# Attention and ternary feed-forward layer: the last heads, the ternary weights and the later stacks without their DMAs and waits

**Profile.** The page is one execution under the profiler, slowest core; times in us unless marked ns, Lnnn a source line. Parts: engine busy times, 40 slices in busy tenths (PEclk is TensorE's granted clock), DMA queues, the critical chain, the costliest instruction groups (busy, mean ns, idle before and its releaser), DMA issues.

```text
span 358.6 us, 7094 instructions; the slowest of 8 cores (355.1 to 358.6 us)
## 1 busy us (share of the span) xinstructions
PE 326.6 (91%) x2747; PEld 193.8 (54%) x2747; DVE 288.7 (81%) x640; ACT 230.7 (64%) x422; POOL 40.9 (11%) x61
## 2 busy tenths in 40 slices
PE   6398999999999999999999999999999699395995
PEld 2388885654454454434544454345455356295985
DVE  2969967999999999999999999975965934535673
ACT  6584435810568878888898888888655476431380
POOL 5000000000022112000100020011560112101000
PEclk9679999999999999999999999999999899978998
DMA  6959999996100000000001014002742000000101
GB/s 149 208 96 113 132 132 136 128 126 144 38 5 5 31 32 24 12 32 3 3 2 32 2 32 130 3 3 64 192 138 81 3 0 12 21 0 3 58 0 58
DMA packets 18097, 21.36 MB, mean 60 GB/s; under 512 B 5748, under 2 KB 11732, under 8 KB 17904
## 3 DMA queue, kind: packets, MB, share of 16 engines
q1 hardware_dynamic: 17992, 20.89, 29.9%
q10 hardware_dynamic: 72, 0.03, 0.0%
HBM read 10.44 MB, written 3.06 MB: 38 GB/s over the span
## 4 chain that ended last, share of the span: by engine, by line
PE 66%; DVE 18%; DMA 7%; issue 4%; ACT 2%; SPq 1%; POOL 0%; POOLq 0%; DVEq 0%; ACTq 0%
PE ps_acc L1584 21%; PE ps_s L1557 16%; PE ps_m L1541 9%; DVE sums_masked L1332 5%; DMA qs<-q_marks_scr 4%; PE ps_acc L1862 2%; DMA x<-in_x 2%; PE ps_acc L405 2%; PE ps_s L231 1%; PE ps_s L232 1%; PE ps_s L233 1%; DVE maxes L1325 1%; PE ps_m L1616 1%; PE ps_s L1511 1%; PE ps_m L1613 1%
## 5 line engine op out<-in xcount | busy, mean ns | idle before, releaser
L1249 ACT ACTIVATE probs<-ps_s 128x512 f32<-128x512 f32 x288 | 155.8, 596 | 49.8 <-PE ps_s L1557 46.0
L1325 DVE TENSOR_REDUCE maxes<-ps_m 128x2 f32<-128x1024 f32 x80 | 96.7, 1220 | 4.0 <-PE ps_m L1541 3.5
L1584 PE MATMUL ps_acc<-probs,vs 128*32 128x256 f32 (+1 forms) x1280 | 92.1, 370 | 1.3 <-ACT acc_sb L1284 0.9
L1557 PE MATMUL ps_s<-qs,ks 58*128 58x512 f32 (+3 forms) x384 | 75.8, 413 | 0.0
L1332 DVE CUSTOM_DVE_ANT_0 sums_masked<-ps_m,window 128x512 f32<-128x512 f32 (+1 forms) x128 | 73.3, 620 | 2.2 <-PE ps_m L1541 0.4
L1541 PE MATMUL ps_m<-ks,qs 56*128 56x512 f32 (+3 forms) x416 | 65.0, 354 | 2.9 <-DVE maxes L1332 1.2
L1557 PEld LDWEIGHTS ps_s<-qs,ks 58*128 58x128 f32 x384 | 35.7, 185 | 52.3 <-ACT probs L1249 45.2
L1584 PEld LDWEIGHTS ps_acc<-probs,vs 128*32 128x32 f32 x1280 | 26.8, 108 | 37.8 <-issue 23.5
L1215 POOL TENSOR_SCALAR_AFFINE_SELECT probs<-probs 128x512 f32<-128x512 f32 x32 | 19.9, 635 | 234.8 <-ACT probs L1249 234.8
L1541 PEld LDWEIGHTS ps_m<-ks,qs 56*128 56x128 f32 x416 | 36.9, 186 | 15.8 <-DVE maxes L1332 6.3
L405 PE MATMUL ps_acc<-w_o 128*128 128x512 f32 x52 | 20.7, 461 | 0.0
(11 more groups left out here) (149 smaller groups left out, 414.2 us busy)
## 6 DMA issues: line engine op xcount, KB each, us to landing
ks<-parts SPq DMA_DIRECT2D x36, 128.0 KB, 13.6
qs<-parts SPq DMA_DIRECT2D x18, 128.0 KB, 10.3
x<-in_x SPq DMA_DIRECT2D x4, 512.0 KB, 9.8
o_scr<-acc_sb SPq DMA_DIRECT2D x7, 256.0 KB, 2.3
ks<-k_marks_scr SPq DMA_DIRECT2D x4, 320.0 KB
latent<-in_L_ffn_w_fc SPq DMA_DIRECT2D x1, 1024.0 KB, 5.4
mx<-in_x SPq DMA_DIRECT2D x2, 512.0 KB, 8.2
latent<-in_L_ffn_w_proj SPq DMA_DIRECT2D x1, 1024.0 KB, 4.7
```

The source lines that it names most:

```text
L1249: act.activation(probs[:, s % RING, bank], ps_s[:, use % BANKS], ACT.Exp).then_inc(ring_taken, 1)
L1325: last = dve.tensor_reduce(most[:, :, p, t, spot], ps_m[:, 2 * slot:2 * slot + 2], AX.X, ALU.max)
L1557: last = pe.matmul(ps_s[:, place, col:col + width], stacks.k[rows, stacks.at(u, p), j * P:(j + 1) * P], stacks.q[c][rows, stacks.at(u, p), ...
L1584: last = pe.matmul(ps_acc[h * VW:(h + 1) * VW, q0 + a - col:q0 + b - col], vs[:, j, GH * u + h], probs[:, s % RING, h, a:b], start=(s in T ...
```

**Timings so far.**

- Time, median of 3 runs: 361.59 us (360.04 to 361.98)
- Time of the profiled execution: 360.31 us
- Its span on the slowest core: 358.6 us
- Spans of all cores: 355.1 to 358.6 us
- TensorE matmuls busy: 326.6 us, 91%
- VectorE busy: 288.7 us, 81%
- ScalarE busy: 230.7 us, 64%
- GpSimd busy: 40.9 us, 11%
- Chain that ended last: PE 66%, DVE 18%, DMA 7%, issue 4%

**Computes.**

```python
x = x + attention(layernorm(x))          # causal, softmax(q k^T / 4) v, then W_proj and b_proj
x = x + feed_forward(layernorm(x))

def bitlinear(x, w):                     # ternary weights, one scale for each output row
    scale = clip(mean(abs(w), axis=1), 1e-5)
    return x @ (clip(round(w / scale), -1, 1) * scale).T

def feed_forward(x):
    h = bitlinear(x, w_fc) + gate * (x @ v.T @ fast_b.T @ u.T)
    r = maximum(h, 0)
    return bitlinear(r * r, w_proj)
```

**Change tried.** The last task's heads are transposed on TensorE with their sums, divided and multiplied by VectorE, and transposed back to the partitions where `project` reads them; the DMAs for it go. All stacks of the later groups are made by turns, in 24 opening items instead of 12, with half a fill for each item in place of one or two, and their copies take one instruction instead of two; the marks are loaded after the turns and are awaited by chunk. The ternary form of the projection comes before both residuals of the first chunk. Of eight squares GpSimd takes three and VectorE five, where VectorE took six and ScalarE two.

```diff
-TURNS = (1 + SHARERS) * GH
+TURNS_FIRST, TURNS = (1 + SHARERS) * GH, NCH * (1 + SHARERS) * GH
...
+W2_ORDER = (2, 3, 0, 1)
...
-    "load_proj": LATE + 9, "proj_bounds": LATE + 17, "proj_ternary": LATE + 17,
-    **{("form_w2", n): LATE + 21 + n for n in range(KH // 2)}, "turn_scales": LATE + 25,
-    "load_second": 2 * TASK_END[-2] + 11, "scale_second": 2 * NS + 1, "split_second": 2 * NS + 2,
+    "load_proj": LATE + 9, "proj_bounds": LATE + 16, "proj_ternary": LATE + 16,
+    **{("form_w2", n): LATE + 20 + n for n in range(KH // 2)}, "turn_scales": LATE + 24,
+    "load_second": 2 * TASK_END[-2] + 11, "scale_second": 2 * NS - 5, "split_second": 2 * NS + 1,
...
-    **{("project", n): LATE + 15 + n for n in range(2)}, "vary_first": LATE + 16, "norm_first": LATE + 17,
+    **{("project", n): LATE + 15 + n for n in range(2)}, "vary_first": LATE + 18, "norm_first": LATE + 21,
...
-TURNED = [(load, y) for load in LOADS[3:6] for y in range(GH)]
+TURNED = [(load, y) for load in LOADS[3:6] + LOADS[9:12] for y in range(GH)]
...
-DVE_SQUARES = 6
-INVERTED, LOWERED, RESIDUAL = 1, 5, 7
-SPLIT, PROJECTED = 4, (5, 6)
+DVE_SQUARES, POOL_SQUARES = (0, 2, 4, 6, 7), (1, 3, 5)
+INVERTED, LOWERED, RESIDUAL = 3, 5, 7
+TURNED_LAST, TURNED_BACK = 1, 3
+SPLIT, PROJECTED = 3, (5, 6)
...
-            load_q_marks(sp, scr, sh.early, 1, sh.early_marks)
+            load_q_marks(sp, scr, sh.early, 1, sh.second_marks)
...
-            load_k_marks(sp, scr, sh.later, sh.late_marks)
+            load_stacks(sp, sh, LOADS[8])
             for c in range(NCH):
+
+                sp.wait_ge(ring_taken, turned_uses(c))
+                load_k_marks(sp, scr, sh.later, sh.late_marks, slice(OWN * c, OWN * (c + 1)))
                 load_q_marks(sp, scr, sh.later, c, sh.late_marks)
-            for load in LOADS[8:12]:
-                load_stacks(sp, sh, load)
...
-                for r in range(2):
-                    rows = slice(ROW * r, ROW * r + TERMS)
-                    dst = sh.later.q[c][rows, y] if what == "q" else sh.later.k[rows, y, c * CH:(c + 1) * CH]
-                    last = act.copy(dst, ps_s[rows, use % BANKS])
-                last.then_inc(ring_taken, 1)
+                rows = slice(0, ROW + TERMS)
+                dst = sh.later.q[c][rows, y] if what == "q" else sh.later.k[rows, y, c * CH:(c + 1) * CH]
+                act.copy(dst, ps_s[rows, use % BANKS]).then_inc(ring_taken, 1)
...
-                elif what == "other" and x[0] == "project":
-                    residual(dve, lead, lead.x[0], lead.x1[0], 0, x[1])
+                    copy_low(dve, lead.o_t, lead.o_in[1], lead.o_copied, lead.o_split, KD + 1, [1], slice(0, ROW))
                 elif x == "vary_first":
+                    for i in range(2):
+                        residual(dve, lead, lead.x[0], lead.x1[0], 0, i)
                     lead.norm.variance(dve, 0)
...
-                        fill(pe, keep["w_o"], ps_acc[:], 1 if x < TURNS else ITEM_FILLS if x + 1 < OPENING else LAST_FILLS)
+                        fill(pe, keep["w_o"], ps_acc[:], x % 2 if x < TURNS else ITEM_FILLS if x + 1 < OPENING else LAST_FILLS)
...
-            spread_last(sp, last_acc, last_sums, lead.last_spread)
-            load_last(sp, last_acc, o_in[1], lead.last_loaded)
-
-            sp.wait_ge(lead.last_inverted, 1)
-            store_last(sp, scr, last_recip, lead.last_stored)
-
-            sp.wait_ge(lead.last_stored, 16)
-            repeat_last(sp, scr, r_in[1], lead.last_loaded)
...
+                    pool.wait_ge(relu_done, KH * n + m + 1)
+                    if n > 0:
+
+                        pool.wait_ge(low_done, KH * (n - 1) + m + 1)
+                    pool.tensor_tensor(square[:, m], relu[:, m], relu[:, m], ALU.mult).then_inc(pool_squared, 1)
...
+            def invert_last():
+
+
+                dve.wait_ge(lead.last_turned, 1)
+                turned_heads = lead.ps_m[:, 0].rearrange("p (y e) -> p y e", e=VW)
+                dve.reciprocal(last_recip[:], turned_heads[:, :, HD]).then_inc(lead.last_inverted, 1)
+
+                dve.wait_ge(lead.last_inverted, 1)
+                dve.tensor_tensor(last_o[:].rearrange("p t (h d) -> p (t h) d", d=HD), turned_heads[:, :, 0:HD],
+                                  last_recip[:].rearrange("p (y o) -> p y o", o=1).to_broadcast([P, TT * GH, HD]),
+                                  ALU.mult).then_inc(lead.last_scaled, 1)
...
-                        copy_low(dve, o_t, o_in[1], o_copied, o_split, KD, [1])
+                        copy_low(dve, o_t, lead.ps_m, o_copied, o_split, KD + 2, [1], slice(ROW, P))
...
-                        copy_high(act, o_t, o_in[1], o_scaled, o_copied, KD, [1])
-                    if m >= DVE_SQUARES:
-                        if n > 0:
-
-                            act.wait_ge(low_done, KH * (n - 1) + m + 1)
-                        act.activation(square[:, m], relu[:, m], ACT.Square).then_inc(act_squared, 1)
+                        copy_high(act, o_t, lead.ps_m, lead.last_back, o_copied, 0, [1], slice(ROW, P))
...
+            def turn_last():
+
+
+                pe.wait_ge(lead.acc_copied, 2 * len(TASKS))
+                last_acc = lead.acc_sb[(len(TASKS) - 1) % 2]
+                for tt in range(TT):
+                    last = pe.transpose(lead.ps_m[:, 0, tt * P:(tt + 1) * P], last_acc[:, tt * P:(tt + 1) * P], keep["ident"][:])
+                last.then_inc(lead.last_turned, 1)
+
+            def turn_back():
+
+
+                pe.wait_ge(lead.last_scaled, 1)
+                for tt in range(TT):
+                    last = pe.matmul(lead.ps_m[ROW:P, 1, tt * P:(tt + 1) * P], last_o[:, tt], keep["ident"][:], start=True, stop=True,
+                                     skip_group_check=True)
+                last.then_inc(lead.last_back, 1)
...
+                    if n == 0 and m == TURNED_LAST:
+                        turn_last()
+                    if n == 0 and m == TURNED_BACK:
+                        turn_back()
                     if n == 0 and m in PROJECTED:
                         project(pe, lead, keep["w_o"], 1, PROJECTED.index(m))
```

More of the change, by code:

```diff
@@ L209, with turned_uses @@
 RING_USES = {event: i for i, event in enumerate(event for event in plan() if event[0] in ("bank", "rows", "turn"))}
+def turned_uses(c):
+    return RING_USES["turn", (TURNS_FIRST if c == 0 else TURNS) - 1] + 1
 def banks_taken(s):
@@ L290, in __init__ @@
         self.xb_done = t.sem("xb_done")
-        self.last_stored = t.sem("last_stored")
-        self.last_spread, self.last_loaded, self.last_inverted = t.sem("last_spread"), t.sem("last_loaded"), t.sem("last_inverted")
+        self.last_turned, self.last_inverted, self.last_scaled = t.sem("last_turned"), t.sem("last_inverted"), t.sem("last_scaled")
+        self.last_back = t.sem("last_back")
         self.turned, self.turned_copied, self.turned_split = t.sem("turned"), t.sem("turned_copied"), t.sem("turned_split")
@@ L356 @@
 SECOND_LOADS = KD * PAIRS - 1 + KD
[L359 to L385, removed]
 def load_x(sp, io, dst, loaded, n):
@@ L391, in load_x, with scale_o @@
     sp.dma_start(dst[:], x_dram[SHARERS * n]).then_inc(loaded, 16)
-def scale_o(pool, o_in, r_in, loaded, count, scaled, tiles=range(KD)):
+def scale_o(pool, o_in, r_in, loaded, count, scaled, tiles=range(KD), rows=slice(0, P)):
     pool.wait_ge(loaded, 16 * count)
     for k in tiles:
-        pool.tensor_tensor(o_in[:, k], o_in[:, k], r_in[:, k], ALU.mult).then_inc(scaled, 1)
+        pool.tensor_tensor(o_in[rows, k], o_in[rows, k], r_in[rows, k], ALU.mult).then_inc(scaled, 1)
 def fill(pe, w_o, bank, count):
@@ L460, in project @@
     ps_o = lead.ps_m[:, i]
-    pe.wait_ge(lead.o_split, KD * (n + 1))
+    pe.wait_ge(lead.o_split, KD * (n + 1) + n)
     if n > 0:
@@ L625, in normalise, with copy_high, copy_low @@
         return last
[L628 to L641, removed]
+def copy_high(act, dst, banks, ready, copied, first, tiles=range(KD), rows=slice(0, P)):
+    for i, k in enumerate(tiles):
+        act.wait_ge(ready, first + i + 1)
+        act.copy(dst[rows, 0, k], banks[rows, k]).then_inc(copied, 1)
+def copy_low(dve, dst, banks, copied, done, first, tiles=range(KD), rows=slice(0, P)):
+    for i, k in enumerate(tiles):
+        dve.wait_ge(copied, first + i + 1)
+        dve.tensor_tensor(dst[rows, 1, k], banks[rows, k], dst[rows, 0, k].bitcast(F32), ALU.subtract).then_inc(done, 1)
 class Stacks:
@@ L683, in __init__ @@
         self.vs_set, self.marks_out, self.maxes_set = t.sem("vs_set"), t.sem("marks_out"), t.sem("maxes_set")
-        self.early_marks, self.late_marks = t.sem("early_marks"), t.sem("late_marks")
-        self.stack_in = {stack: t.sem(f"stack_in{stack[0]}_{stack[1][0]}") for stack in sorted({stack_of(load) for load in LOADS if load not in LOADS[3:6]})}
+        self.early_marks, self.second_marks, self.late_marks = t.sem("early_marks"), t.sem("second_marks"), t.sem("late_marks")
```

(79 more changed lines are left out.)

**Forecast.** The prediction took TensorE to bound the kernel in most stretches. Last heads 5.9, ternary form 4.2 and opening 1.9 us sum to 12.0 us: 361.6 less 12.0 is 349.6 us, range 346.0 to 353.0.

**After the run.** The kernel now needs 3.0% less time.

The changed kernel takes 351.0 us (median of 4 runs; before 361.66 us beside it, median of 4), a ratio of 0.9699 with a 95% interval of 0.9664 to 0.9734. Its profiled execution took 350.97 us.

A forecast was written before the change was run, and what follows sets the result against it.

The forecast's parts named there:

- the ternary form: First chunk's projection: with the ternary form ahead of residuals and variance, TensorE's 3.57 us wait and slow start go; 4.2 us.
- the last heads: First chunk's feed-forward stage: DMA wait and lower clock go, 8.5 us; less new work and waits, about 5.9 us gained.
- the opening: Opening items: no wait for second-chunk marks, and twelve items at VectorE's rate; together 1.9 us, perhaps less.
- the lower clock behind the wait: Ternary form: TensorE's slow start after the 3.57 us wait goes too; put at 0.6 us within the 4.2 us.
- The lower clock: Last heads: 6 us of projection and first layer at clock 0.50 would take 3 us at the full clock.
- The new matmuls on TensorE: Last heads: four transposes and four matmuls are added on TensorE, costing about 1 us.
- two short waits of some 0.8 us each: Last heads: TensorE waits twice because VectorE's division stands behind its squares; some 0.8 us each.
- The wait of 0.87 us for the marks: Opening: the first item's wait for second-chunk marks, no longer needed, goes; 0.87 us.
- the twelve added turns: Opening: the added turns were to fit beneath VectorE's rate, at no cost.
- Half of the fills: Opening: with half the fills gone, twelve items run at VectorE's 1.23 us instead of 1.33; 0.1 us each.
- The strongest rival: GpSimd's and VectorE's squares disturb each other, six low parts 2 us late each; with later marks near 366 us; slower 0.02.
- the later marks: Part of the slower case: marks issued only after twelve turns hold up the third task by 4 us; slower 0.02.

**Why the time was right and its three terms were not.**

The forecast was 349.6 us, in a range of 346.0 to 353.0; measured were 351.0 us. The direction and the three places were right, the sizes were not: the ternary form gave 1.8 us more than its term, the last heads 2.8 and the opening about 1.5 us less. These errors partly cancelled, so that the time came out within 1.4 us of the forecast is in part luck.

**Ternary form: counted as 4.2 us, measured 6.0 us.** This is the main cause of the outcome: the change lets VectorE form the ternary weights before the first chunk's residuals, so that TensorE no longer waits for them. With the old order put back alone the kernel took 357.05 instead of 351.0 us, and only the stretch between the first projection and the feed-forward layer grew, from 22.27 to 28.30 us. The mechanism was as forecast: two residuals and a variance stood ahead of the ternary form on VectorE, and TensorE waited 3.57 us for the last operation. The term that was too small is the lower clock behind the wait, put at 0.6 us. On the traced core alone the matmuls behind the wait were slow for longer than that (the second four transposes still took 0.99 us, later ones 0.66), and other cores lost more: that core's stretch took 27.52 us, the mean of all eight 28.17. With fills in the wait, and the wait left as long as it was, the stretch fell by 2.3 us and the granted clock behind it rose from 0.55 to 1.00. The Trainium skill, page "TensorE: Matmul & The Clock Gate", section "What's actually happening" in its Part 1, has it that "the default state is throttled, and activity releases the throttle"; the runs agree, since fills whose results nobody reads were enough (0.55 without, 1.00 with).

**Last heads: counted as 5.9 us, measured 3.1 us in the stage (24.30 to 21.25 us) and 3.4 with their DMAs put back alone.** The places were read rightly: a wait of 5.5 us for the heads' DMAs in the mean of the cores, a lower clock behind it, and after the change a clock of 1.00 throughout. Three terms of the sum failed, all in the same direction.

- The lower clock was counted as 3 us, from the traced core. There the second chunk's projection and the two tiles of the first layer beside it took 8.36 us before; over the eight cores they took 7.60 us, and after the change 5.69. So 1.9 us were to be had. The traced core had the longest stage of the eight, 25.19 us.
- The new matmuls on TensorE were counted as about 1 us. Without its waits, the stage up to that projection grew from 8.5 to 10.3 us: 1.8 us.
- The "two short waits of some 0.8 us each" measured 1.26 and 1.38 us. They are an order, not a latency: VectorE idled 1.73 us, then took a square and a low part, and then the division for which TensorE was waiting. With the division and the low part of the heads one tile earlier, and nothing else changed, both waits were gone and the kernel took 348.0 us.

With that last edit the stage lasted 18.28 us, 6.0 less than before the change. That this is the forecast gain of 5.9 us is chance: the forecast had 1.6 us of waits in it, and that kernel has none.

**Opening: counted as 1.9 us, measured 0.4 us in the mean of the cores and 1.2 us by the times.** (Its own terms, 0.87 us and twelve times 0.1, add up to 2.1.) Two steps failed. The wait of 0.87 us for the marks stood on one core of the eight, the one that was read; over all cores the first item starts at 53.03 us before and 53.15 us after. And the twelve added turns did not fit beneath the row maxima of VectorE, as was assumed: the first twelve items became 0.67 us shorter (16.21 to 15.54), but the next twelve, which carry the added turns, 0.64 us longer (14.87 to 15.51), and the whole opening went from 43.45 to 43.16 us. Half of the fills gave no 0.1 us an item either: items now alternate between 1.22 us without a fill and 1.34 us with one, a mean of 1.28 where 1.23 was counted. There was little to gain there: with the old opening put back VectorE was busy for 41.77 of 42.80 us.

**The strongest rival** was that squares on GpSimd would hold up VectorE. The overlap exists: in the changed kernel one of VectorE's differences took 1.17 us beside a square of GpSimd, where all 16 took 0.67 to 0.69 us before. But TensorE's waits went without moving a square, so it carries none of the waiting that could be seen. Nor did the later marks hold up a task: the attention stretch took 172.95 us before and 173.02 after.

Nothing changed where nothing was forecast: the second chunk's feed-forward layer to the last add took 20.19 us before and after.

**What to carry to other kernels.**

Price a wait of TensorE with what follows it: here 3.75 us of standing still cost 6.0, and fills alone gave 2.3 back. When an exchange by DMA is replaced by engine work, the new path must get its place in each engine's order by when its input is there; two indices were worth 3 us. A gain that is read on one core should be looked up on the others before it enters a sum: here the traced core had the only wait for marks, the longest stage of the last heads and nearly the shortest one of the ternary form.

**What the runs showed of the hardware.**

- The lower clock behind a wait is not a fixed price: the same order cost 27.49 to 30.02 us on the eight cores without fills, and 26.02 us on every one with them. The mean granted clock of the stretch was 0.94 on the cores with about 27.5 us, 0.83 on those with 29.49 and 30.02, and 1.00 with the fills. What sets the difference between the cores is open.
- Taking out a fill of 0.50 us ahead of a turn gave back only 0.1 us of an item's 1.34: behind the fill the turn's two matmuls took 0.64 us, without it 0.86 us.
- VectorE and GpSimd got in each other's way in SBUF work: beside a square of 1.04 us on GpSimd, VectorE's difference of 0.69 us took 1.17; with the division one tile earlier VectorE's differences stayed at 0.68 to 0.69 and GpSimd's square took 1.37 us. In both pairs the one that started later was the longer one (299.87 behind 299.45 us, and 299.41 behind 299.20). The Trainium skill, page "GPSIMD Engine Reference", section "Key points", says that GpSimd shares its SBUF interfaces with VectorE and contends with its instructions of two SBUF inputs; the difference is such an instruction, and these rows agree with it, though no run here took the overlap away by itself.
